# An earlier normalize on VectorE at step 12, and an earlier copy of turned routing weights on ScalarE

## What was changed

In the maxima of step 12, VectorE normalizes the turned output of step 10 before the three maxima instead of between the second and the third. In the feed-forward part ScalarE copies batch 2's turned routing weights in slot C of item 5, behind batch 3's norm in slot B of item 5; before, it did so in slot B of item 6, behind the rounding of item 5's hidden values. No operation is added or taken away.

```diff
+TURN_FIRST = 12
...
                       (5, "B"): [("norm", 3)],
-                      (6, "B"): [("route_turn", 2)],
+                      (5, "C"): [("route_turn", 2)],
                       (6, "C"): [("x2_turn", 3)],
...
                 for name, b in between_at.get(i - 2, ()):
                     long_part(name, b)
+                turn_first = i - 2 == TURN_FIRST
+                if turn_first:
+                    normalize(outputs)
                 dve.wait_ge(m_nat, 3 * i + 1)
                 tile_0()
...
                 context()
-                if outputs >= 0:
+                if outputs >= 0 and not turn_first:
                     normalize(outputs)
                 dve.wait_ge(m_nat, 3 * i + 3)
                 tile_1()
```

## What the kernel has to compute

```python
x = x + xattn(layernorm(x), ctx)     # 16 heads of size 8: causal self-attention plus attention to 64 context rows
h = layernorm(x).reshape(1024, 128)
aff = sigmoid(h @ Wr + br)           # 32 experts
top_v, top_i = top_k(aff, 8)
w_full = zeros(1024, 32); w_full[token, top_i] = top_v / (sum(top_v) + 1e-9)
shared = (silu(h @ Wg_s + bg_s) * (h @ Wu_s + bu_s)) @ Wd_s + bd_s
gate = silu(einsum('th,ehi->eti', h, Wg) + bg)
up = einsum('th,ehi->eti', h, Wu) + bu
down = einsum('eti,eih->eth', gate * up, Wd) + bd
x = x + shared + einsum('te,eth->th', w_full, down)
```

## Baseline

| | before |
|---|---|
| time, median of three | 198.81 us (198.47 to 198.85) |
| the profiled execution: time, span | 198.38 us, 196.6 us |
| mean granted TensorE clock | 0.999 of full speed |
| TensorE matmul busy | 186.8 us, 95% |
| VectorE busy | 149.9 us, 76% |
| ScalarE busy | 137.6 us, 70% |
| GpSimd busy | 111.6 us, 57% |
| TensorE's share of the chain that ended last | 73% |

### One profiled run, no edit

How to read it: one execution, slowest core, us unless ns; L and a number is a source line. 1 busy time by engine, 2 the same in 40 slices (tenths; PEclk the granted TensorE clock), 3 DMA queues, 4 the chain that set the end, 5 groups by cost and what they waited for, 6 DMA issues and landing times.

```text
span 196.6 us, 4006 instructions
## 1 busy us (share of the span) xinstructions
PE 186.8 (95%) x1254; PEld 138.8 (71%) x1254; DVE 149.9 (76%) x343; ACT 137.6 (70%) x280; POOL 111.6 (57%) x181
## 2 busy tenths in 40 slices
PE   7969999999999999998999999799999999999992
PEld 2537667777778777765775888588788888888671
DVE  2999997677659765896683879759777888887982
ACT  3546899787899887987788584875655556555471
POOL 6889994556396699839936567776622333000020
PEclk9999999999999999999999999999999999999999
DMA  4454423232243333500211103030000000000003
GB/s 114 107 144 122 122 71 79 57 80 68 63 105 95 77 80 76 132 12 17 66 42 43 40 0 80 12 77 17 0 0 0 3 0 0 0 2 0 3 0 107
DMA packets 20434, 10.40 MB, mean 53 GB/s; under 512 B 11881, under 2 KB 18542, under 8 KB 20414
## 3 DMA queue, kind: packets, MB, share of 16 engines
q1 hardware_dynamic: 19290, 9.24, 18.6%
q0 software_dynamic: 672, 0.69, 1.4%
q10 hardware_dynamic: 452, 0.23, 0.5%
HBM read 4.51 MB, written 0.52 MB: 26 GB/s over the span
## 4 chain that ended last, share of the span: by engine, by line
PE 73%; POOL 14%; issue 5%; DVE 4%; DMA 1%; ACT 1%; DVEq 0%; POOLq 0%
PE psum L1752 10%; PE psum L1417 7%; PE psum L1418 7%; PE psum L1419 7%; PE psum L1518 5%; PE psum L1574 5%; PE psum L1611 5%; PE psum L1599 5%; POOL hid_lo L739 4%; PE psum L1621 4%; PE psum L1517 3%; PE psum L1579 3%; POOL ckey_rows L457 3%; PE psum L1747 3%; PE psum L1583 2%
## 5 line engine op out<-in xcount | busy, mean ns | idle before, releaser
L982 ACT ACTIVATE gate<-psum,bias_cols 128x512 f32<-128x512 f32 (+2 forms) x35 | 23.5, 674 | 24.2 <-PE psum L1419 24.2
L844 ACT ACTIVATE probs<-psum 128x512 f32<-128x512 f32 x64 | 36.2, 596 | 2.3 <-PE psum L1579 1.1
L739 POOL TENSOR_TENSOR hid_lo<-hid,hid_hi 128x512 fp32r<-128x512 f32 x13 | 16.8, 1289 | 30.2 <-ACT hid_hi L991 30.1
L1361 DVE SCALAR_TENSOR_TENSOR gated<-psum,bias_cols,gate 128x512 f32<-128x512 f32 x32 | 24.0, 749 | 10.7 <-ACT gate L982 10.6
L1518 PE MATMUL psum<-key_blocks,query_rows 96*128 96x512 f32 x48 | 24.1, 544 | 0.0
L1373 DVE TENSOR_TENSOR hid<-gated,psum 128x512 f32<-128x512 f32 x32 | 21.9, 685 | 1.9 <-PE psum L1747 0.3
L658 POOL TENSOR_TENSOR w_late_lo<-w_ffn,w_late_hi 128x384 fp32r<-128x384 f32 x11 | 12.8, 1162 | 18.0 <-ACT w_late_hi L856 18.0
L991 ACT CAST hid_hi<-hid 128x512 fp32r<-128x512 f32 (+1 forms) x33 | 20.2, 613 | 2.5 <-DVE hid L1373 1.6
L1145 DVE TENSOR_REDUCE row_max<-psum 128x4 fp32r<-128x512 f32 x16 | 11.0, 688 | 13.4 <-PE psum L1518 13.3
L1149 DVE TENSOR_REDUCE row_max<-psum 128x4 fp32r<-128x1024 f32 x16 | 19.4, 1214 | 0.0
L1417 PE MATMUL psum<-xT_hi,w_late_hi 128*128 128x512 f32 x42 | 16.8, 400 | 0.1
(11 more groups left out here) (208 smaller groups left out, 516.6 us busy)
## 6 DMA issues: line engine op xcount, KB each, us to landing
query_rows<-queries SPq DMA_DIRECT2D x46, 64.0 KB, 2.1
key_rows<-keys SPq DMA_DIRECT2D x39, 32.0 KB, 1.9
w_ffn<-in_L_ffn_Wg SPq DMA_DIRECT2D x16, 64.0 KB, 1.9
w_ffn<-in_L_ffn_Wu SPq DMA_DIRECT2D x16, 64.0 KB, 2.1
w_ffn<-in_L_ffn_Wd SPq DMA_DIRECT2D x16, 64.0 KB, 2.0
ckey_rows<-ckeys POOLq DMA_DIRECT2D x12, 32.0 KB, 2.1
key_rows<-keys POOLq DMA_DIRECT2D x9, 32.0 KB, 2.2
x_sb<-in_x SPq DMA_DIRECT2D x2, 128.0 KB, 2.7
```

Source lines behind the costliest of these rows:

```text
L739: pool.tensor_tensor(hid_lo[:, n % 3, :], hid[:, n % 3, :], hid_hi[:, n % 3, :].bitcast(F32), ALU.subtract).then_inc(pool_lo_done, 1)
L844: act.activation(probs[:, i % 2, c, :], bank(B_ST + c % 2), ACT.Exp, scale=SCALE).then_inc(exp_done, 1)
L982: act.activation(gate[rows_of(n), n % 3, part], psum[of, B_GATE + n % 2, part], ACT.Silu, bias=bias_cols[of, BIAS_GATE + u:BIAS_GATE + u + ...
L1361: dve.scalar_tensor_tensor(out=gated[:, n % 3, :], in0=bank(B_UP + n % 2), scalar=bias_cols[:, BIAS_UP + u:BIAS_UP + u + 1], in1=gate[:, n ...
```

## Timing with the edit

About level: a run takes 0.39% less time than it did.

| | before | after |
|---|---|---|
| time, median of 20 | 198.83 us (198.28 to 199.99) | 198.00 us (197.37 to 198.89) |
| the profiled execution: time, span | 198.38 us, 196.6 us | 198.40 us, 196.7 us |

The ratio is 0.9961, with a 95% interval of 0.9950 to 0.9973: 0.78 us less (0.0039 of 198.83). The prediction said 198.1 us.

What follows compares the result with a forecast made beforehand. The prediction took TensorE to bound the kernel at both places, as it hardly idles there. Its sum was 198.81 - 0.70 = 198.1 us, range 197.6 to 198.7.

Steps and rivals of the forecast that it cites:

- the early normalize on VectorE: Step 12: normalizing first closes TensorE's idle 0.78 us ahead of step 11's sums, yet gains only 0 to 0.1 us.
- one wall behind that gap: Step 12: TensorE's turn of batch 0's weights still needs the PSUM bank VectorE reads for xT_lo until 91.71.
- the copy would take 0.67 us of idle time away: Feed-forward part: batch 3's x turn starts at once after item 6's last matmul, saving 0.67 us, perhaps 0.85.
- the term taken into the sum, 0.70: Whole kernel: the gain subtracted from 198.81 us, with most of the feed-forward saving expected to reach the end.
- the price: ScalarE's weight rounding, gate 6 and hidden values 5 come 0.36 us later; GpSimd's low half some 0.3, just in time.
- the slower way that the prediction named: Feed-forward part: the copy's 0.36 us delays TensorE's router product through the low halves; end about 199.2 us; slower: chance 0.07.
- the gain would reach the end: From batch 3's turn to item 12 and beyond: TensorE is dense, so most of the gain reaches the end.

## Afterwards

### Why the prediction was right: one wait of two was TensorE's last

The prediction was 198.1 us, and 198.00 us was measured against 198.83 before.

The main cause: ScalarE's copy of batch 2's turned routing weights, taken ahead of a weight rounding, a gate and a rounding of hidden values, ends before TensorE needs the shared PSUM bank, so TensorE no longer stands idle ahead of the turn of batch 3's normalized x. With that move alone the kernel took 197.78 us against 198.68, ratio 0.9959 (0.9948 to 0.9971); the whole change gave 0.9961 (0.9950 to 0.9973).

- That the early normalize on VectorE would bring 0 to 0.1 us was right. The sums of step 11 lost their idle 0.78 us, but 0.86 us appeared ahead of the turn of batch 0's weights, which needs the bank that VectorE reads last in the same dense stretch. With the early normalize alone the kernel took 198.86 us against 198.68, ratio 1.0005 (0.9992 to 1.0018).
- The prediction named one wall behind that gap, the shared bank. There was a second close by: GpSimd's key blocks for step 15. With the early normalize alone and batch 0's weights turned a step later, TensorE stood 1.17 us ahead of the masked products of step 15, which came 5.05 us behind VectorE's norm of batch 1, as before (5.04), and 0.10 us behind the key blocks' end; that it waited for them is read from these times, as no run moved the blocks alone. That kernel as a whole was 1.1% slower, for another reason: the copy of the turned weights came behind two exponentials, TensorE waited 0.99 us for it, and the next sums started 1.49 us later behind that norm.
- That the copy would take 0.67 us of idle time away, perhaps 0.85, was right in its mechanism, and the term taken into the sum, 0.70, was a little small. From the start of the last matmul of item 6 to the turn it was 1.17 us and became 0.34: 0.83 us. A matmul's record of 0.50 us overlaps its successor by 0.16 us where nothing waits, so the idle time of 0.67 us leaves that much out. "TensorE: Matmul & The Clock Gate" of the Trainium skill gives, in Back-to-back issue gap, about 216 ns between isolated matmuls of 512 columns at full clock, and about 131 ns in a sustained stream. This trace is near the first, though its matmuls are a stream: 0.23 us between starts, with 0.39 to 0.40 us for each record.
- That the price would stay hidden was right, but only just. The prediction put it at 0.36 us on ScalarE, the length of the copy's record; taking off the 0.89 us by which the profiled execution ran late, the rounding of item 5's hidden values came 0.27 us later than before (127.05 and 125.89 us) and GpSimd's low half 0.26 us, where some 0.3 was expected. The low half ended at 129.02 us. TensorE's weight load that reads it stood idle for it for 0.16 us and started at 129.07, and the matmul ran at 129.19 without delay. In the kernel before the low half was ready 1.09 us ahead of its weight load; the delay of 0.26 us and TensorE's earlier arrival have used that up. The low half of x ended at 129.16 and the router's first weight load started at 129.23, its product at 129.42, 0.23 us behind the matmul ahead, as before. So the slower way that the prediction named, from the copy through the low halves into the router's product to about 199.2 us, was not taken, but it was near: for the low half of the hidden values at most 0.12 us was left, by an estimate from its weight load and its matmul (129.07 to 129.19).
- That the gain would reach the end was right. From batch 2's routing turn to the turn of the output near the end it was 68.69 us before and 67.82 after, 0.87 us less; with the copy alone 67.81, with the normalize alone 68.69. The waits of TensorE's matmuls behind this place are the same before and after (0.17 us for a low half of hidden values near 139.5 us, 0.46 us ahead of the last turns of the output), so nothing of the gain was lost in them; the prediction had only said that most of it would arrive.
- The cause is TensorE's wait and not ScalarE's order: with ScalarE as before, and TensorE doing the gate matmuls of item 7 ahead of the turn, the kernel took 197.89 us against 198.68, ratio 0.9967 (0.9954 to 0.9979), and in its trace some 0.16 us of the wait was left: from batch 2's routing turn to the turn near the end it took 67.96 us.

"Perfetto Trace Analysis" of the Trainium skill advises, in Optimization Strategy, to find the gaps between slices on the contended engine and the semaphore that each waits for. In this case both gaps, 0.78 and 0.67 us, stand in the list of TensorE's waits. The profile puts the first down to issue and the second to ScalarE's copy; that the first waited for the normalize shows in its times, 0.10 us behind that operation's end. Only the second was worth its length.

### What to carry to other kernels

Before a gap of the bounding engine is given a price, look for the next thing that this engine will wait for, and ask whether its producer gets any earlier; if that producer only does the same work in another order, the gap moves and nothing is won. Where a small reader holds a shared buffer, either let the reader run ahead of larger work that has time to spare, or give the waiting engine other work first. Look also at the waits of the weight loads, since they show how much room is left before a matmul is held up. Measure such a move by distances between events in one trace, since an execution can start a stretch 0.9 us late for reasons far ahead of it.

### What the runs showed of the hardware

In the kernel with the early normalize and the later turn of batch 0's weights the granted clock of TensorE fell. Its windows (columns: stretch, its length, then busy time and count for TensorE's matmuls, its weight loads, VectorE, ScalarE and GpSimd, then the granted clock, DMA share, GB/s):

```profile
93.00:96.00 3.00, 2.73 (x19) 2.39 (x19) 1.98 (x5) 1.68 (x4) 3.00 (x6) 1.00 0.27 66
96.00:98.00 2.00, 1.01 (x12) 0.81 (x14) 0.90 (x1) 1.11 (x3) 1.77 (x4) 1.00 0.37 89
98.00:99.00 1.00, 1.00 (x19) 0.43 (x20) 0.22 (x1) 0.00 (x0) 0.33 (x2) 0.93 0.07 20
99.00:101.00 2.00, 2.00 (x11) 1.31 (x8) 0.26 (x1) 1.19 (x4) 0.00 (x0) 0.50 0.40 98
```

TensorE had stood idle for 1.17 and 0.99 us, and was busy for 1.01 of the 2 us from 96 to 98; from 99 to 101 us the clock was 0.50, the lower of its two levels (1.2 GHz). In the kernel before, where it was busy without a break from 93 to 99, the clock stayed at 1.00. Not every execution of this kernel had it: two with a mean clock of 1.000 took 200.18 and 200.57 us, and the profiled one, at 0.986, took 201.65. Its trace divides the cost. The sums of step 12 started 1.49 us later behind batch 1's norm than in the kernel before, at full clock. From there to the turn of batch 1's weights it took 10.55 us (97.93 to 108.48) against 9.03 before (96.17 to 105.20), 1.52 us more in the stretch in which the clock was low, and from that turn to batch 2's 19.03 us in both. The two parts add up to 3.0 us, as do the times (201.65 against 198.68). "TensorE: Matmul & The Clock Gate" of the Trainium skill says, in its part on the clock gate, that recent activity sets the clock between these levels, and this agrees.
